# A four-layer gated attention and mixture-of-experts kernel: its loops over token and expert tiles written out as straight code

## What was changed

The helpers `loop` and `probe` go, and the three loop helpers call `body` once for every tile in Python. Each engine's program then has no loop left; `i`, `q`, `b` and the counts of `Steps` are plain numbers, so every wait, slice and address made from them is a constant. The operations on data, their order and their semaphores stay. Expert numbers are still read from a table at run time (`value_load`). The test in `wait` that drops a wait for zero or less now applies to every tile.

```diff
-        def loop(eng, steps, first, last, body):
-
-            before = steps.count if steps else 0
-            n0 = probe[0] if steps else 0
-            with eng.Fori(first, last) as q:
-                if steps and n0:
-                    steps.count = before + (q - first) * n0
-                body(q)
-            if steps:
-                steps.count = before + (last - first) * n0
-
-        probe = [0]
-
         def token_tiles(eng, steps, body):
 
-
-            def pair(q, b, end=False):
-                for u in range(2):
-                    body(2 * q + u, u, q, b, 0 if not end else (1 if u == 0 else 2))
-            before = steps.count if steps else 0
-            pair(0, 0)
-            probe[0] = steps.count - before if steps else 0
-            loop(eng, steps, 1, NTB // 2, lambda q: pair(q, 0))
-            loop(eng, steps, NTB // 2, NT // 2 - 1, lambda q: pair(q, 1))
-            pair(NT // 2 - 1, 1, True)
+            for i in range(NT):
+                body(i, i % 2, i // 2, i // NTB, max(0, i - (NT - 3)))
 
         def token_quads(eng, steps, body):
...
+            for i in range(NT):
+                body(i, i % 4, i // 4)
 
         def expert_tiles(eng, steps, n, body, at=None, between=None):
...
+            for i in range(n):
+                if at and between and i == 2 * at:
                     between()
-                pair(at)
-                loop(eng, steps, at + 1, q1, pair)
-            else:
-                loop(eng, steps, 1, q1, pair)
-            for k in range(3):
-                i = 2 * q1 + k
-                body(i, i % 2, i // 2, 2 - k)
+                body(i, i % 2, i // 2, min(3, n - 1 - i))
```

More of the change, by code:

```diff
@@ L263, in token_quads @@
-        def token_quads(eng, steps, body):
[L266 to L273, removed]
-        def expert_tiles(eng, steps, n, body, at=None, between=None):
[L278 to L287, removed]
-                    between()
-                pair(at)
-                loop(eng, steps, at + 1, q1, pair)
-            else:
-                loop(eng, steps, 1, q1, pair)
-            for k in range(3):
-                i = 2 * q1 + k
-                body(i, i % 2, i // 2, 2 - k)
+        def token_tiles(eng, steps, body):
+            for i in range(NT):
+                body(i, i % 2, i // 2, i // NTB, max(0, i - (NT - 3)))
```

## What the kernel has to compute

```python
x = x + tanh(g_xattn[0]) * L0_xattn(layernorm(x), ctx, ctx, projection)      # random features, exp
x = x + tanh(g_ffn[0])   * L0_ffn(layernorm(x), ...)                         # silu, hidden 1024, shared expert
x = x + tanh(g_xattn[1]) * L1_xattn(layernorm(x), ctx, ctx, side, mask, ...) # 16 heads, softmax over 154 keys
x = x + tanh(g_ffn[1])   * L1_ffn(layernorm(x), ...)                         # silu(W1 x) * (W2 x), hidden 512
x = x + tanh(g_xattn[2]) * L2_xattn(layernorm(x), ctx, ...)                  # similarity attention, two softmaxes
x = x + tanh(g_ffn[2])   * L2_ffn(layernorm(x), ...)                         # relu, hidden 1024, shared expert
x = x + tanh(g_xattn[3]) * L3_xattn(layernorm(x), ctx, W, b)                 # linear, mean of the context
x = x + tanh(g_ffn[3])   * L3_ffn(layernorm(x), ...)                         # gelu, hidden 512, shared expert
return x

# each ffn: the two best experts of a token by its router's score
top_k_gates, top_k_idx = top_k(gate_logits, 2)
out = shared(x) + sum(gate_e * w2_e @ act(w1_e @ x) for the two experts e)
```

## Baseline

| | before |
|---|---|
| median of 3 runs | 2203.07 us (2195.97 to 2220.69) |
| span of the profiled execution (the trace has no other time for it) | 2189.9 us, 39820 instructions |
| PE (matmul) busy | 1809.6 us, 83% |
| DVE (VectorE) busy | 941.9 us, 43% |
| POOL (GpSimd) busy | 554.1 us, 25% |
| ACT (ScalarE) busy | 489.4 us, 22% |
| mean granted TensorE clock | 0.884 |

### One profiled run, no edit

One profiled execution on the slowest core, in us unless ns is written; L12 is line 12 of the kernel. 1 busy time (PEld: TensorE's weight loads), 2 busy tenths in 40 slices (PEclk: granted clock), 3 DMA queues, 4 the chain that ended last, 5 costly groups with the idle time before them and its releaser, 6 DMA issues.

```text
span 2189.9 us, 39820 instructions
## 1 busy us (share of the span) xinstructions
PE 1809.6 (83%) x11386; PEld 1606.9 (73%) x11387; DVE 941.9 (43%) x2051; ACT 489.4 (22%) x1601; POOL 554.1 (25%) x700
## 2 busy tenths in 40 slices
PE   4889999996399995399963896999999955889990
PEld 2579999996177774399962785898999943679990
DVE  3542222223577774154545375432222234354434
ACT  1111111111155453011100101222332310222330
POOL 1046000002554551422233000460000032051125
PEclk9999999998599995699985596999999975589995
DMA  9322011111223100211122072221111125221214
GB/s 393 133 74 84 29 36 36 38 34 61 90 80 117 41 6 17 80 48 48 48 68 94 10 297 68 68 82 31 36 38 34 36 65 191 81 99 62 72 62 120
DMA packets 73287, 169.94 MB, mean 78 GB/s; under 512 B 13917, under 2 KB 51857, under 8 KB 68369
## 3 DMA queue, kind: packets, MB, share of 16 engines
q1 hardware_dynamic: 49233, 103.45, 13.4%
q0 software_dynamic: 24000, 65.86, 9.2%
HBM read 118.53 MB, written 50.72 MB: 77 GB/s over the span
## 4 chain that ended last, share of the span: by engine, by line
PE 77%; DVE 7%; issue 6%; POOL 5%; DMA 3%; ACT 1%; DVEq 1%; SPq 0%; POOLq 0%; ACTq 0%
PE ps L860 29%; PE ps L871 25%; POOL arena L534 4%; PE ps L546 3%; PE ps L850 2%; PE ps L657 2%; PE ps L627 2%; DVE xn L1061 1%; POOL xn_rows L508 1%; PE ps L644 1%; PE ps L814 1%; PE ps L830 1%; PE ps L730 1%; PE ps L731 1%; PE ps L585 1%
## 5 line engine op out<-in xcount | busy, mean ns | idle before, releaser
L871 PE MATMUL ps<-W,arena 128*128 x2512 | 576.2, 380 | 0.6 <-ACT arena L1032 0.6
L871 PEld LDWEIGHTS ps<-W,arena 128*128 128x128 f32 x2512 | 462.2, 190 | 55.6 <-issue 1.0
L860 PEld LDWEIGHTS ps<-xT,arena 128*128 128x128 f32 x3520 | 412.9, 193 | 11.4 <-issue 5.9
L860 PE MATMUL ps<-xT,arena 128*128 128x128 f32 x3520 | 414.0, 276 | 4.7 <-DVE arena L1442 2.5
L517 POOL DMA_DIRECT2D y_rows<-tiles x156 | 117.4, 753 | 878.4 <-DVE tiles L1521 457.3
L1032 ACT ACTIVATE arena<-ps,b1T 128x128 f32<-128x128 f32 x660 | 182.7, 379 | 429.7 <-PE ps L860 429.7
L1442 DVE COPY arena<-W 128x2048 f32 x110 | 136.0, 1236 | 325.8 <-PE ps L860 324.8
L860 PEld LDWEIGHTS ps<-xT,W 128*128 128x128 f32 x2128 | 255.8, 194 | 9.1 <-issue 4.4
L860 PE MATMUL ps<-xT,W 128*128 128x128 f32 x2128 | 256.9, 278 | 3.4 <-issue 3.4
L546 PE MATMUL ps<-ident,xn 128*128 128x128 f32 x288 | 89.8, 415 | 172.5 <-DVE xn L1061 111.7
L546 PEld LDWEIGHTS ps<-ident,xn 128*128 128x128 f32 x288 | 43.9, 205 | 212.0 <-issue 121.7
(11 more groups left out here) (228 smaller groups left out, 1972.9 us busy)
## 6 DMA issues: line engine op xcount, KB each, us to landing
W<-in_w SPq DMA_DIRECT2D x18, 2048.0 KB, 16.1
tiles<-xn_rows SPq DMA_DIRECT2D x156, 128.0 KB, 2.0
y_rows<-tiles POOLq DMA_DIRECT2D x156, 128.0 KB, 2.0
W<-in_w SPq DMA_DIRECT2D x8, 1536.0 KB, 6.3
W<-in_w SPq DMA_DIRECT2D x9, 1024.0 KB, 4.8
xn_tokens<-xn SPq DMA_DIRECT2D x48, 128.0 KB, 1.7
tiles<-xn_tokens SPq DMA_DIRECT2D x48, 128.0 KB, 2.0
xn_rows<-misc POOLq DMA_DIRECT2D x7, 640.0 KB, 23.8
```

Of the source, the lines that this page charges most:

```text
L860: m = pe.matmul(ps[2 * u + c // 4][:, c % 4 * P:(c % 4 + 1) * P], w1[l % 2][u][:, k * up + c * P:k * up + (c + 1) * P], xT[:, u, k, :], st ...
L871: m = pe.matmul(ps[4 + 2 * u][:, 0:D], hT[:, u, c * P:(c + 1) * P], W[:, bass.ds(e * WSIZE[l] + (DK * up + c * D), D)], start=(c == 0), st ...
```

## On the chip

The edit saved 0.78% of the run time.

| | before | after |
|---|---|---|
| median of 8 runs | 2203.47 us (2195.97 to 2220.69) | 2181.89 us (2178.74 to 2196.53) |
| ratio, 95% interval | | 0.9922 [0.9896, 0.9949] |
| span of the profiled execution | 2189.9 us | 2178.8 us (its own time 2180.54 us) |
| instructions in the trace | 39820 | 33913 |
| matmul busy, granted clock | 1809.6 us, 0.884 | 1811.0 us, 0.882 |

The change gave 0.8%: 17 us by the ratio, 21.6 us between the medians. A ratio leaves out runs that were over 1.5% above the fastest of the same kernel, so it need not be that of the medians. The work of the engines is as it was; 5907 instructions fewer were run: 6845 fewer of register work and branches, 941 more that only wait for a semaphore.

The account below looks back on a forecast made before the run. The prediction took TensorE to bound the kernel (77% of the slowest chain, issue time 6%). Savings of 10 us (layer 1 attention), 16 us (router) and 10 us (layers 2 and 3 attention) made 36 of 2203 us: 2167 us, range 2120 to 2215 us.

Parts of the forecast that it names:

- The expert loops: Expert matmul loops: register work runs beside TensorE, no gap at the loop's turn, so writing them out brings close to nothing.
- The router loops: Router loops of 4 layers: the turn's cost goes, about 0.5 us for each of 8 pairs per layer, 16 us.
- The attention loop of layer 1: Layer 1 attention: constants remove issue pieces behind VectorE's register work, about 0.6 us per tile, 16 tiles, 10 us.
- The first pass of layer 2's attention and the attention of layer 3: These two attention loops: the same VectorE tail as layer 1 goes, 0.3 us for 32 tiles, 10 us.
- Fetches of instructions: Counted as nothing; rival: late fetches, 162 new packets at 0.4 us, cost 65 us, 2232 us; over 1% slower: 0.12.

## Looking back

### Why the prediction was wrong in two of its steps

The forecast was 2167 us, a gain of 36 us; measured were 2181.89 us and 0.8%, some 17 us. The direction was right. That the time lies in the range of 2120 to 2215 us is partly luck: 20 of the 36 us did not come at all, and about half of what came was from the start of the program, which was no term of the sum.

The main cause of the measured outcome: writing out the loops of TensorE, ScalarE and VectorE gave all of it (alone: ratio 0.9927 [0.9896, 0.9958]; SyncE's and GpSimd's loops alone: 1.0003 [0.9985, 1.0022]). In the traces it has two parts of about equal size: the four router loops fell by 10.2 us in sum, from 90.92 to 80.72 us, and TensorE began 9.2 us earlier in the mean of four traces against four (15.6 us, not 24.8 us). The first is understood; of the second, the engines whose code brings it are known, and how is not.

*The expert loops, most of the time, were forecast to give close to nothing.* Right: TensorE goes from block to block without a gap at the loop's turn, 7.24 to 7.25 us apart in layer 0 both before and after. The 1.0 us that layers 0 and 1 lost is in the first block of 32 matmuls of layer 0, which took 5.22 us before and 6.24 us after: 22 of its matmuls came 0.21 us behind the one ahead, in place of 12, and the others 0.11 us. The profile's first record of the clock, at 1.00, begins where the spacing changes, at 124.2 and 117.0 us, so the block ran longer at the lower level. The 6.0 us of layer 2 and the 1.3 us of layer 3 between the two traces are mostly spread: 1.3 and 0.0 us between means of four traces.

*The router loops were forecast to give 16 us, 0.5 us for a pair of tiles.* The mechanism was right and the size was off: 10.2 us, or 0.32 us for each of 32 pairs. The piece of 0.42 us at the turn was taken from one loop, that of layer 2, whose chain also waits for the store of the normalized tile; not each turn is on the chain. With the router loops alone written out they gave the same 10.3 us, and with them alone put back as hardware loops they took 91.08 us again. By the timed runs the router's part is less sharp: written out alone it gave a ratio of 0.9976 [0.9952, 0.9999].

*The attention loop of layer 1 was forecast to give 10 us by the register work on its chain.* This step failed: the loop took 253.80 us before and 253.71 after, and a tile at full clock 14.71 to 14.79 and 14.73 us. The pieces of 0.32, 0.25 and 0.24 us behind VectorE's register work stood on the chain, but they stood ahead of VectorE's normalization, which ended 0.15 us after a product on GpSimd in most tiles, whenever it had begun: it took 1.45 us when it began late and 2.06 us when it began early, and 0.41 us anywhere else. The Trainium skill, "SBUF — State Buffer", section "Who interferes with whom", says that VectorE and GpSimd share a pair of ports, and that of a `tensor_scalar` in VectorE's two-port mode and a GpSimd instruction the one that comes second is blocked until the other ends. The trace agrees in the ends, 0.15 us apart; but 0.15 us is less than the 0.41 us that the instruction takes alone, so the trace does not show that all of it was held, nor in which mode it ran. With that product left out and every hardware loop kept, the loop fell by 14.9 us to 238.87 us and TensorE's gap of 0.7 us was gone, with the register work still in place. A tile at full clock then took 13.82 us, with hardware loops and with straight code alike. So the chain named the last link truly, but a saving ahead of a wait for another engine was counted as if that wait would not grow.

*The first pass of layer 2's attention and the attention of layer 3 were forecast to give 10 us, by register work of VectorE at the end of each tile, 0.3 us for each of 32.* This step failed: both are unchanged (38.68 and 38.68 us for the first pass, 60.78 and 60.78 us for layer 3's attention). The chain before has TensorE alone in both. In the first pass:

```profile
1190.34 0.81 PE ps L731 x2
1191.14 0.62 PE ps L546 x2
1191.76 1.03 PE ps L730 x4
```

and in layer 3:

```profile
1850.59 1.15 PE ps L815 x2
1851.74 0.62 PE ps L546 x2
1852.36 1.71 PE ps L814 x4
```

In both TensorE came from 43.7 and 42.2 us without a matmul and ran at a granted clock of 0.50, the level of 1.2 GHz (1184 to 1222 and 1831 to 1886 us), with matmuls for 37.97 of 38 and 54.91 of 55 us; at that clock nothing of VectorE's work came onto the chain. The term was carried over from another loop without a look at the chain of these two.

*The start was not in the sum.* It fell by 6.2 us between the two traces. TensorE's first matmul waits for the last of the small loads, before:

```profile
PE ps L559 <- DMA rb<-in_rb: 24.7, 1, 24.7
```

and after:

```profile
PE ps L516 <- DMA rb<-in_rb: 18.4, 1, 18.4
```

No loop runs ahead of it, and nothing in the profile before pointed to it.

*Fetches of instructions were counted as nothing, and were the strongest way to a slower kernel, with 162 new packets of 0.4 us each on the chain.* No row gave that 0.4 us. The packets went from 54 to 164, three times, and TensorE's idle time before the downward matmuls went from 0.6 to 0.2 us in sum: they held nothing up that the traces show.

The sum, with the means of four traces for the start and the expert loops of layers 2 and 3 (0.0 for layer 3) and the two traces for the rest: 9.2 (start) + 10.2 (router) + 0.9 (attention, layer 0) + 1.5 (gathers) - 1.0 - 1.3 (expert loops) = 19.5 us, beside 17 us by the ratio of the timed runs (its interval is 11 to 23 us).

### What to carry to other kernels

In these traces register work in a loop cost time only where the engine that does it was last on the chain and what stood behind it didn't wait for a third engine: look at the instruction that follows the register work, and whether its duration is that of its shape (0.41 us here) or that of somebody else's instruction (1.4 to 2.1 us). Read the chain of each loop by itself before a term is carried from one to the other, and compare single tiles at the same granted clock before the totals of a loop: one total here spread by 14 us, its tiles at full clock hardly at all. Where a change moves the code of a whole program, compare the stages that it doesn't touch as well, over several traces: here the start gave as much as any loop.

### What was not expected of the hardware

The start of the program followed the code of engines that issue no transfer in it. In four traces with the computing engines' loops as hardware loops the first matmul came at 24.0 to 25.6 us, in four with them written out at 14.1 to 18.5 us. SyncE issues the same loads in the same order, but they land at other times; VectorE's statistics on the tiles of x, which wait for the first four loads, show it. SyncE and GpSimd straight:

```profile
4.30 2.87 DVE L1153 BATCH_NORM_STATS2 st<-X 128x6 f32<-128x256 f32 x8 [4.16 <-DMA X<-in_x]
8.39 1.41 DVE L1153 BATCH_NORM_STATS2 st<-X 128x6 f32<-128x256 f32 x4 [1.23 <-DMA X<-in_x]
11.45 1.40 DVE L1153 BATCH_NORM_STATS2 st<-X 128x6 f32<-128x256 f32 x4 [1.65 <-DMA X<-in_x]
```

The computing engines straight:

```profile
5.04 5.87 DVE L1153 BATCH_NORM_STATS2 st<-X 128x6 f32<-128x256 f32 x16 [5.04 <-DMA X<-in_x]
```

In the one the loads of x come 1.2 to 1.7 us late, and the small ones behind them 24.8 us after the start; in the other there is no wait after the first. The packets of the transfers narrow it down. In all eight traces the first packets of GpSimd's eight stores of zeros (xn_rows<-misc, 640 KB each but for one) start at 9.6 to 10.2 us, and by 10 us 2343 to 2480 of the 3252 packets of x and the small loads have started, in either group. At 14 us the four traces with straight code on the computing engines have 0, 0, 6 and 41 of them left, the four with hardware loops there 96, 141, 160 and 250, and the first matmul comes later the more were left (with one near pair, 24.66 and 24.84 us, the other way round). The last of them start 0.2 us apart, about what a packet of the stores takes (0.196 us in the median of before). So what isn't through ahead of the stores seems to come in between them one by one. No run moved those stores, so this is read from the traces and not shown by an experiment.

Why straight code on the computing engines gets more of the loads through is open: nothing was tried that would change the size or the place of the code without its loops.
